# Stacked operand of the first convolution: two DMA queues for the first half group, the high part sent before the low part, and an early first ScalarE instruction

### What does this kernel compute?

```python
x: [32, 1, 10240] f32
def _cnorm(x, g, b):                      # over the 128 channels
    m, v = mean(x, axis=1), var(x, axis=1, ddof=1)
    return (x - m) * rsqrt(v + EPS) * g + b
h = relu(_cnorm(conv(x, conv0_w, stride 5, pad 3)))    # 1 -> 128 channels, 10 taps, 2048 long
h = relu(_cnorm(conv(h, conv1_w, stride 4, pad 2)))    # 128 -> 128, 8 taps, 512 long
h = relu(_cnorm(conv(h, conv2_w, stride 2, pad 1)))    # 4 taps, 256 long
h = relu(_cnorm(conv(h, conv3_w, stride 2, pad 1)))    # 4 taps, 128 long
imp = sigmoid(mlp(h)) ; h = relu(_cnorm(pool 128 -> 64 tokens by the cumulated imp))
h = h + sparse_attention(layernorm(h))    # 64 of 128 keys kept
h = h + ffn(layernorm(h))                 # 2 layers, 16 routed experts and a shared one
```

### Which lines change?

SyncE's stacking is cut into parts. The two copies of the high part are sent as soon as `xh` is written; only the low part waits for `xl`. For the very first half group the second copy of the high part is sent by ScalarE's queue instead of SyncE's. The negated last MLP bias `neg3`, until now made by VectorE in its later setup, is made by ScalarE as its first instruction, as soon as the constants are loaded.

```diff
+        def stack_part(queue, part, src):
+            for q in range(QT):
+                m = min(KB, KQ - KB * q)
+                queue.dma_start(xst[KB * part:KB * part + m, q, :].bitcast(F32),
+                                src[KB * q:KB * q + m, :].bitcast(F32)).then_inc(s_xst, 16)
...
                 sp.wait_ge(s_xh, 2 * g + k + 1)
+                stack_part(sp, 0, xh)
+                if g + k > 0:
+                    stack_part(sp, 1, xh)
                 sp.wait_ge(s_xl, 2 * g + k + 1)
-                for part, src in enumerate((xh, xh, xl)):
-                    for q in range(QT):
-                        m = min(KB, KQ - KB * q)
-                        sp.dma_start(xst[KB * part:KB * part + m, q, :].bitcast(F32),
-                                     src[KB * q:KB * q + m, :].bitcast(F32)).then_inc(s_xst, 16)
+                stack_part(sp, 2, xl)
...
                 do(xh[:, :], xs[:, :], ACT.Copy).then_inc(s_xh, 1)
+                if g == k == 0:
+                    sc.wait_ge(s_rows, 2)
+                    sc.wait_ge(s_xh, 1)
+                    stack_part(sc, 1, xh)
...
             def exp3(g):
+                sc.wait_ge(s_neg3, 1)
                 sc.wait_ge(s_m3, g + 1)
...
             sc.wait_ge(s_const, 32)
+            do(neg3[:, :], vec[:, B3:B3 + 1], ACT.Copy, scale=-1.0).then_inc(s_neg3, 1)
...
             def later_small():
 
-                step(V.tensor_scalar(neg3[:, :], vec[:, B3:B3 + 1], -1.0, None, ALU.mult))
                 ve.wait_ge(s_setup, 4)
```

More of the change, by code:

```diff
@@ L205, in build @@
         s_mlpw, s_setup, s_dset = sem("mlp_weights_loaded"), sem("setup_pe"), sem("setup_dve")
+        s_neg3 = sem("mlp3_bias_negated")
         s_rows, s_ready = sem("stack_rows_set"), sem("buffers_set")
```

### What did one profiled run look like?

How to read it: one execution, slowest core, us unless ns; L and a number is a source line. 1 busy time by engine, 2 the same in 40 slices (tenths; PEclk the granted TensorE clock), 3 DMA queues, 4 the chain that set the end, 5 groups by cost and what they waited for, 6 DMA issues and landing times. The chain is left out here.

```text
span 810.4 us, 11571 instructions
## 1 busy us (share of the span) xinstructions
PE 724.2 (89%) x3785; PEld 595.5 (73%) x3785; DVE 461.3 (57%) x1709; ACT 319.3 (39%) x563; POOL 284.5 (35%) x393
## 2 busy tenths in 40 slices
PE   4278879999999999999999999999999998978616
PEld 2156768788888888888888888888888887756415
DVE  4366252562659664966496538664866286393460
ACT  0213333353355445544544454544554433431111
POOL 1123252543355135423542344334443442401000
PEclk9997889999999999999999999999999997685555
DMA  5000304111010201020102010101010100010200
GB/s 185 27 26 11 88 1 140 31 65 36 1 37 0 89 1 43 2 89 1 43 2 81 8 43 2 60 29 34 1 58 22 40 21 0 20 40 0 59 0 7
DMA packets 26860, 29.25 MB, mean 36 GB/s; under 512 B 7936, under 2 KB 20656, under 8 KB 26544
## 3 DMA queue, kind: packets, MB, share of 16 engines
q1 hardware_dynamic: 26800, 28.51, 11.7%
HBM read 16.57 MB, written 3.28 MB: 24 GB/s over the span
## 5 line engine op out<-in xcount | busy, mean ns | idle before, releaser
L374 PE MATMUL pA<-h,wch 128*128 128x512 f32 x640 | 215.1, 418 | 5.1 <-POOL h L2340 5.1
L374 PEld LDWEIGHTS pA<-h,wch 128*128 128x128 f32 x640 | 122.1, 196 | 36.0 <-issue 7.6
L374 PE MATMUL pA<-h,wcl 128*128 128x512 f32 x320 | 129.7, 405 | 0.0
L1735 DVE SCALAR_TENSOR_TENSOR h<-pZ,h 128x512 fp32r<-128x512 f32 x128 | 86.7, 686 | 60.8 <-ACT h L1176 60.4
L2336 POOL TENSOR_TENSOR rstd<-vare,cst 128x4 f32<-128x4 f32 (+1 forms) x64 | 64.9, 1014 | 157.4 <-DVE vare L1742 157.4
L1176 ACT ACTIVATE h<-pZ 128x512 fp32r<-128x512 f32 x128 | 73.9, 596 | 66.5 <-PE pZ L374 66.5
L1176 ACT ACTIVATE y<-y,vec 128x512 f32<-128x512 f32 (+1 forms) x64 | 49.5, 784 | 77.5 <-DVE y L1747 77.5
L374 PE MATMUL pZ<-xst,w0s 101*128 101x512 f32 x128 | 60.3, 495 | 19.8 <-DMA xst<-xl 15.4
L374 PEld LDWEIGHTS pA<-h,wcl 128*128 128x128 f32 x320 | 62.3, 195 | 15.5
L2340 POOL TENSOR_SCALAR h<-y 128x512 fp32r<-128x512 f32 x48 | 30.3, 631 | 114.7 <-ACT y L1176 114.7
L2364 POOL TENSOR_TENSOR h<-y,h 128x512 fp32r<-128x512 f32 x48 | 66.4, 1384 | 2.4
(11 more groups left out here) (176 smaller groups left out, 1306.6 us busy)
## 6 DMA issues: line engine op xcount, KB each, us to landing
wr<-sums SPq DMA_DIRECT2D x64, 128.0 KB, 2.0
xst<-xh SPq DMA_DIRECT2D x64, 66.0 KB
xt<-in_x SPq DMA_DIRECT2D x16, 176.0 KB
xst<-xl SPq DMA_DIRECT2D x32, 66.0 KB
wr<-in_wr SPq DMA_DIRECT2D x2, 1024.0 KB, 5.7
sums<-wr SPq DMA_DIRECT2D x2, 1024.0 KB, 4.6
xst<-xh SPq DMA_DIRECT2D x32, 44.0 KB
g<-in_wconv SPq DMA_DIRECT2D x1, 1024.0 KB, 7.7
```

The lines of the kernel that those rows point to most:

```text
L374: return nc.tensor.matmul(out, lhs, rhs, start=start, stop=stop)
L1735: V.scalar_tensor_tensor(out=h0[:, 1, j, :, 1:1 + NW], in0=pZ[t % 2][:, :].rearrange("p (b w) -> p b w", b=2), scalar=0.0, in1=h0[:, 0, j, ...
```

### How long did it take before?

| | before |
|---|---|
| median time | 813.01 us |
| profiled execution: time, span | 812.2 us, 810.4 us |
| mean granted TensorE clock | 0.915 |
| PE busy | 724.2 us (89%) |
| DVE, ACT, POOL busy | 461.3, 319.3, 284.5 us |
| PE busy from 200 to 740 us | 526.18 of 540 us |
| PE idle before conv0's matmuls, the execution over | 19.8 us, of which 15.4 us end with the DMA `xst<-xl` |
| the two longest of those waits for `xst<-xl` | 10.30 us (ends at 29.97 us), 3.48 us (ends at 61.73 us) |
| ScalarE table loads | 17, 1,283 ns each |

### What did the forecast say?

The prediction took the opening's serial path, with TensorE waiting for conv0's stacked operand, as the bound. Gains of 5.4 + 2.9 + 1 + 1 = 10.3 us, less about 1 us for clock drops, gave 803.8 us, range 799.5 to 808.

### What happened to the run time?

Change in run time: -1.5%.

| | before | after |
|---|---|---|
| median time | 812.41 us (810.56 to 818.14, 4 runs) | 801.76 us (800.99 to 803.32, 4 runs) |
| profiled execution: time, span | 812.2 us, 810.4 us | 801.55 us, 799.8 us |
| mean granted TensorE clock | 0.915 | 0.914 |
| idle before conv0's matmuls, of it ended by `xst<-xl` | 19.8 us, 15.4 us | 11.1 us, 6.3 us |

The ratio is 0.9852, with a 95% interval from 0.9817 to 0.9888: the kernel is faster by 1.5%, and by the two medians alone by 10.65 us (1.3%). The ratios given here are not the quotients of the medians, so both are told where it matters.

A forecast was written before the change was run, and what follows sets the result against it.

The forecast's parts named there:

- First half group: Opening, first conv0 matmul: earlier table load and DMA issues on two queues move it to about 24.6 us, 5.4 us won.
- The strongest rival: Two queues slow each other, first part gives 3 us only; clock drops on the full stretch: 815 us, no chance of its own.
- Second half group: Second conv0 wait: nine issues from 50.2 us land by 58.8 us, leaving 0.5 of 3.48 us: 2.9 us won.
- The clock behind the second wait: After the second wait: granted clock, 0.59 for 4 us before, should stay up, giving about 1 us.
- The third wait: A third wait on the same DMA: worth at most 1.6 us, counted as 1 us.
- that nothing behind hangs on a clock of its own: Opening's serial path: what starts earlier there moves everything behind it; no separate size given.
- drops falling elsewhere: Deduction from the summed gains for clock drops falling elsewhere: about 1 us.
- The full stretch only shifts: From 200 us on: TensorE is full and only shifts; no separate gain counted.

### Why was the prediction right, and where it was not?

The kernel went from 812.41 to 801.76 us (ratio 0.9852, 0.9817 to 0.9888). The forecast was 803.8 us with a range of 799.5 to 808. The main cause: in the opening TensorE waits for the stacked conv0 operand of the first three half groups with nothing else to do, and the change cut these waits from 10.30, 3.48 and 1.60 us to 4.82, 1.05 and 0.38 us and kept the clock up behind the second. In the two traces the same instruction starts earlier in the changed kernel, which is called its lead: 6.19 us at 30 us, 9.10 at 62, 10.62 at 84, and still 10.64 us at 792 us. With the early sending taken away for all half groups but the first, the second wait was 3.10 us again, the lead in the full stretch 5.10 instead of 10.64 us, and the kernel took 808.28 us (ratio 0.9924, 0.989 to 0.9958).

**First half group: forecast 5.4 us, measured 5.5.** The matmul moved by 6.19 us, but 0.70 us of that came with the constants, which VectorE's first instruction could use at 4.32 instead of 5.02 us. They land anywhere between in eight traces, with the table load early or late, so nothing ties this to the change and it is luck. Less it, the lead is 5.5 us in each of the five traces that have the whole first part. Putting the table load back took 1.36 us from it, putting the second copy back on SyncE's queue 2.33 us. The remaining 1.8 us is the start of the DMAs at the high copy's end instead of the low part's: SyncE's first one came 1.80 us after the high copy before, and 0.02 us after it now. This start was not taken back alone. The table load was expected at the constants' arrival; it ran at 0.73 us, which made no difference. The strongest rival, two queues that slow each other to the pace of one, did not hold: SyncE's three took 2.50 us and ScalarE's three 3.38 us side by side, and the low part's three went out in 2.29 us as before. The Trainium skill (page "DMA: Bandwidth & Descriptors", section "Issuing engines are not separate DMA queues") says that issuing from several engines saves only the time of issue; the trace agrees, since nine DMAs went from 7.2 us of issue to 4.84 us (17.58 to 22.42 us), and the matmul still came 1.36 us after the last one.

**Second half group: forecast 2.9 us, measured 2.9.** The lead grew from 6.19 to 9.10 us. What was cut is the time from the high copy's end to the first DMA, from 3.27 us to 0.08 us; the six DMAs behind it took 0.29 us longer than before. In the kernel before, `xl` took GpSimd 1.29 us, but it stood behind a subtraction of 2.38 us for conv1's weights. The forecast left 0.5 us of the wait and 1.05 us is left, though the operand landed just when it was expected to. TensorE came to the wait earlier: at 51.58 us, 6.67 us before its old 58.25 us and not 6.19. A pair of conv1's matmuls ahead of it took 0.76 us where it had taken 1.05 us. In the three other traces with the first and second half group as in the changed kernel the lead grew by 2.2 to 2.7 us, as their six DMAs of the high part took 5.09 to 5.64 us to issue instead of 4.92.

**The clock behind the second wait: forecast 1 us, measured 1.4.** ScalarE's conv0 ReLUs lead by 9.26 us at 62 us and by 10.63 us at 68 us, because the clock stayed at 1.00 where it was 0.50 for 3 us. Of eight traces the two with a wait of 3.48 and 3.10 us show the drop (0.53 and 0.65 in the 3.5 us behind it); the six with waits of 0.29 to 1.5 us have 1.00 there. The Trainium skill (page "TensorE: Matmul & The Clock Gate", section "HAM oscillation — how this bites in real kernels") describes waits for a DMA after which the next work starts at the lower clock. This trace agrees, with 0.50 behind the 3.48 us wait.

**The third wait: forecast 1 us, measured 1.2, but not kept.** The wait went from 1.60 to 0.38 us, and the lead was 11.85 us at the matmul behind it. By 200 us it was back at 10.54 us; between lie clock drops in both kernels. With the third half group onward made to wait again, the wait was 2.27 us and the lead in the full stretch 7.01 us, where the changed kernel beside it had 10.39. This may mean that the wait is worth more than 1 us once the first two are short. But other kernels gained 2 to 4 us in the same stretch by their clock, and the times do not resolve it: 799.88 us against 800.25 us for the changed kernel beside it. Whether a low clock is part of the price is not shown either: it was 0.52 behind the 2.27 us, but the changed kernel has 0.57 from 85 to 89 us too, after a wait of 0.38 us.

**The step that failed: that nothing behind hangs on a clock of its own, so that whatever is won first is kept.** The sum came out near, but its terms are not kept one by one. Without the early table load the lead was 8.18 us at 84 us and 10.29 us at 259 us, and with one queue 6.53 us and 10.87 us, both as much as the changed kernel has. Between these times TensorE runs with short pauses and the granted clock falls now and then: its mean from 60 to 150 us was 0.87 in the changed kernel and 0.89 and 0.92 in these two. Over 90 us that is an estimated 2 and 4 us of full clock, as much as the 2.1 and 4.3 us by which their leads grew. What decides how many drops an execution takes there is not shown. The forecast had 1 us for drops falling elsewhere; it was 2 to 4 us.

So the time does not tell whether the first half group's 1.36 and 2.33 us count: the two kernels took 805.2 us and 806.54 us (ratios 0.9894 and 0.9904), above the 0.9852 and 0.9815 of the changed kernel, but the intervals overlap. One traced execution of each shows no loss at 259 us; with one queue it was the fastest of ten. That stays open. What is shown is that the later half groups' part holds, in the time and in the trace.

**How much of the hit is luck.** The forecast of the lead was 9.3 us and the two traces have 10.64. Of these 0.70 us is the early landing of the constants, and the rest, 9.94 us, is near the 5.5, 2.9 and 1.4 us of the first two half groups and the clock, without the third wait. That the lead was the same at 259 and 792 us is luck as well: in a second trace of the changed kernel it went from 10.39 to 2.25 us at 589 us and back to 6.73 us, by clock drops alone.

**The full stretch only shifts: right for the waits, not for the clock.** With the high part sent early up to the third half group and late behind it, the lead at 259 us was 11.73 us and the time 802.8 us. TensorE was busy for 439.39 of the 440 us from 200 to 640 us, as in the kernel before, so the early sending had no wait to cut there. The clock's drops do fall in this stretch, as the second trace shows.

### What carries over to other kernels?

In an opening that is one serial chain, send each part of an operand when it is written, and start it on a second queue where the issues themselves are the length of the chain: add up issue time, 0.8 us for each DMA here, before the bytes. Look at what stands ahead of the last part on its engine: here 1.29 us of work was done only 3.2 us after its input was ready. Price a wait with the clock behind it: the TensorE wait of 3.48 us cost 1.4 us more in matmuls at the lower clock. Do not read a term of a microsecond from the time of a kernel that scatters over 10 us; read it from the start of the same instruction in two traces, corrected by when the first data landed. Read it close behind the change, as further on the clock's drops of that one execution are in it too.

### What did the runs show of the hardware that was not expected?

- The granted clock falls in the full stretch too, where the trace shows no idle time of TensorE, and not at the same places in two executions of the same kernel: 1.00 and 0.97 from 260 to 650 us, for leads of 10.59 and 2.25 us at 589 us. At 792 us the second had 6.73 us again, because the trace before had its own drops between. But it is not free scatter either: the kernel with the table load in its old place, traced on another chip, has 0.83, 0.79, 0.76 and 0.76 in 280 to 290, 370 to 378, 448 to 462 and 534 to 548 us, just as that second trace has, and a lead of 6.67 us at the end. What sets the places is open.
- The constants, 419.5 KB among other loads, were there between 4.32 and 5.02 us in eight traces, and the whole opening moved with them.
- The first table load ran at 0.73 us in the changed kernel, though the program's wait for the constants stands ahead of its instruction, which ran at 4.32 us. In the kernel before it began at 17.69 us, when `xs` was ready. Why one wait holds it back and the other does not is open.
- Six DMA issues in a row on one queue took from 4.63 to 5.68 us (4.92 us at 44 us, 4.68 us at 74 us in one trace).
